# Routing taken off its own stage: one half of the batches beside attention, the other beside stored expert products

### What does this kernel compute?

```python
x = x + tanh(g_xattn) * attention(ctx, layernorm(x))      # softmax over exp features of 120 context rows
y = layernorm(x)
t = einsum('bnd,ed->ben', y, gate_query) / exp(log_temp)
for _ in range(6):                                         # Sinkhorn, per batch
    t = t - logsumexp(t, axis=-2)                          # over the 16 experts
    t = t - logsumexp(t, axis=-1)                          # over the 256 tokens
gates, idx = top_k(exp(t), 32)
h = gelu(expert_in @ w1 + b1); out = h @ w2 + b2           # per expert, on the gathered rows of y
x = x + tanh(g_ffn) * scatter_add(gates * out)
```

### Which lines change?

Routing is one half of the batches at a time (0 to 7, then 8 to 15), and the attention block takes it all in.

- Half 0: six Sinkhorn rounds in 12 quarters of attention's iterations 11 to 14, the top-8 rounds in the next four, the row list in iteration 15. Its transposes use attention's two shared PSUM banks.
- After iteration 15 a fixed list of steps (the window) holds what is left of attention, the six rounds of half 1, and 32 raw steps: the hidden products of experts 0 to 3 for half 0 (four experts times eight slices), which are stored to SBUF before bias and gelu. The weights' w1 part is loaded and split for them, and later that of expert 0 again, with w2.
- The experts are unrolled, with no loop registers. For experts 0 to 3, half 0 starts from the stored products; the order mixes such steps with full steps of the other half. From expert 4 on the order is that of before.
- Tiles that attention no longer needs share their place with the stored products, the rows and the weights.

```diff
+RAW = 4
+SINKHORN_AT = B - 5
+def window_steps():
+    yield from (("fc", 1, 13), ("x2T", 0, 13), ("values", 1, 15), ("logits", 0, 13), ("x2", 1, 13), ("turn", 0, 0),
+                ("fc", 0, 14), ("sums", 0, 15), ("x2T", 1, 13), ("turn", 0, 1), ("raw", 0, 0),
+                ("fc", 1, 14), ("x2", 0, 14), ("raw", 0, 1), ("logits", 1, 13), ("raw", 0, 2),
...
+                ("x2", 1, 15), ("logits", 0, 15), ("raw", 1, 1), ("x2T", 1, 15), ("raw", 1, 2), ("logits", 1, 15))
+    at = M + 3
...
+    for n in range(SINKHORN):
+        yield "shift", n, 0
+        yield from raw_step(at)
+        yield "sum", n, 0
+        yield from raw_step(at + 1)
+        yield "to_n", n, 0
+        yield from raw_step(at + 2)
+        yield "norm", n, 0
+        yield from raw_step(at + 3)
+        if n < SINKHORN - 1:
+            yield "to_e", n, 0
+        at += 4
+    yield "affinity", 0, 0
+
+def sinkhorn(i, c):
+    at = 4 * (i - SINKHORN_AT) + c - 1
+    return (at // 2, at % 2) if 0 <= at < 2 * SINKHORN else (None, None)
...
+            def keep_raw(e, m):
...
+                act.wait_ge(raw_done, M * e + m + 1)
+                act.activation(stash[e][:, m, :], hidden_ps[m % 2][:, :], ACT.Copy).then_inc(raw_kept[0], 1)
...
+            def split_w0_hi(m):
+                if m == 0:
...
+                    act.wait_ge(raw_done, M * RAW)
+                act.wait_ge(w0_in[m % W_RING], 32 * (m // W_RING + 1))
+                act.activation(w_hi[0][:, m, :], w_in[m % W_RING][:, :], ACT.Copy).then_inc(w0_hi_done, 1)
...
+            def raw_step(e, m):
+                u = M * e + m
+                pe.wait_ge(w1_done, u + 1)
+                if m == 0:
+                    pe.wait_ge(rows_done, KD * e + KD)
+                if u < 2:
+                    pe.wait_ge(max_taken, 2 * 4 * B)
+                else:
+                    pe.wait_ge(raw_kept[m % 2], (u - 2) // 2 + 1)
+                for n, (d, w, x) in enumerate((d, w, x) for d in range(KD)
+                                              for w, x in ((w1_hi, x_hi), (w1_hi, x_lo), (w1_lo, x_hi))):
+                    ins = pe.matmul(hidden_ps[m % 2][:, :], w[e % 2][:, m, d * P:d * P + P], x[e % 2][:, d, :],
+                                    start=(n == 0), stop=(n == 3 * KD - 1))
+                ins.then_inc(raw_done, 1)
...
+                    if phase == 0:
+                        route_shift(0, n)
+                        route_sum(0, n)
+                    if phase == 1:
+                        take_to_n(n)
...
+def expert_steps():
...
+    early, late, every = range(M // 2), range(M // 2, M), range(M)
+    order = a(0, every) + b(0, early)
+    for e in range(1, RAW):
+        order += in_turn(b(e - 1, late), a(e, early)) + in_turn(a(e, late), b(e, early))
+    order += b(RAW - 1, late)
+    for e in range(RAW, E):
+        order += a(e, every) + b(e, every)
+    return order
...
-            over(pe, expert)
-            last_out_steps(1)
+            for q in range(len(ORDER)):
+                if q in FULL_NO:
+                    hidden_step(q)
+                if 2 <= q < len(ORDER) - HELD + 2:
+                    out_step(q - 2)
+                if q in TURNS:
+                    turn_rows(*TURNS[q])
```

More of the change, by code:

```diff
@@ L75, in uses @@
+def sinkhorn(i, c):
+    at = 4 * (i - SINKHORN_AT) + c - 1
+    return (at // 2, at % 2) if 0 <= at < 2 * SINKHORN else (None, None)
+def uses(order, kinds):
     table = {}
     for i in ITERATIONS:
-        for step, part, offset, _ in order:
-            if 0 <= i + offset < B:
+        for step, part, offset, c in order:
+            n, phase = sinkhorn(i, c)
+            if step in ("to_n", "to_e"):
+                if phase == ("to_e", "to_n").index(step) and (n > 0 or phase == 1):
+                    table[step, 0, n] = len(table)
+            elif 0 <= i + offset < B:
@@ L79, in uses, with attention_and_routing @@
                 table[step, part, i + offset] = len(table)
-    return table
-A_USE, B_USE, V_USE = uses(A_ORDER), uses(B_ORDER), uses(V_ORDER)
+    for step, part, b in window_steps():
+        if step in kinds:
+            table[step, part, b] = len(table)
+    return table
+A_USE = uses(A_ORDER, ())
+B_USE = uses(B_ORDER, ("fc", "logits"))
+V_USE = uses(V_ORDER, ("x2T", "values"))
 def there(b):
     return 0 <= b < B
-def attention(nc, dram, keep, arena):
+def attention_and_routing(nc, dram, keep, dying, live, arena):
@@ L91, in attention, with sb2 @@
     with ExitStack() as ctx:
         sb = arena.take
+        def sb2(name, shape, dt=F32):
+            return [arena.take(f"{name}{h}", shape, dt) for h in range(2)]
         def ps(name):
@@ L261, in _ @@
                     store_x2(i - 2, 0)
+                if i == B - 2:
+                    for m in range(M):
+                        load_w1(m)
+            for step, part, b in window_steps():
+                if step == "fc" and part == 1:
+                    store_x1(b)
+                elif step == "x2":
+                    store_x2(b, part)
+                elif step == "sums":
+                    spread_recip(b)
+                elif step == "raw" and part + 1 < RAW:
+                    load_w1(M * (part + 1) + b)
+            for m in range(M):
+                load_w0(m)
             for p in range(2):
@@ L347, in _ @@
                             split_max(i + 1, 1)
+            normalise(B - 2)
+            fetch_rows(1)
+            for step, part, b in window_steps():
+                if step == "x2":
+                    inv_std2(b, part)
+                elif step == "normed":
+                    normalise_half(b, 0)
+                elif step == "raw" and part + 1 < RAW:
+                    split_w1_lo(M * (part + 1) + b)
+                elif step == "turn" and b == 1 and part + 2 < RAW:
+                    fetch_rows(part + 2)
+            for m in range(M):
+                split_w0_lo(m)
         @block.scalar
@@ L447, in _ @@
                             take_values(i, 0)
+            exponents(B - 1, 3)
+            for step, part, b in window_steps():
+                if step == "x2T":
+                    take_x2(b, part)
+                elif step == "values":
+                    take_values(b, part)
+                elif step == "turn":
+                    round_rows(part, b)
+                elif step == "raw":
+                    if b % 2 == 0:
+                        keep_raw(part, b)
+                    if part + 1 < RAW:
+                        split_w1_hi(M * (part + 1) + b)
+                elif step == "shift":
+                    route_exp(1, part)
+                elif step == "sum":
+                    route_log(1, part)
+                elif step == "to_n":
+                    route_over_n(1, part)
+                elif step == "affinity":
+                    take_affinity(1)
+            act.preload_act_table_set("gelu_apprx_tanh_and_others")
+            for m in range(M):
+                split_w0_hi(m)
         @block.tensor
@@ L637, in _ @@
                             route(i - 3, 1)
+            scores(B, 0)
+            for step, part, b in window_steps():
+                if step == "fc":
+                    project(b, part)
+                elif step == "x2T":
+                    turn_x2(b, part)
+                elif step == "values":
+                    for half in range(2):
+                        values(b, part, half)
+                elif step == "logits":
+                    route(b, part)
+                elif step == "turn":
+                    turn_rows(part, b)
+                elif step == "raw":
+                    raw_step(part, b)
+                elif step == "to_n":
+                    if part == 0:
+                        pe.wait_ge(exp_done, 2 * 4 * B)
+                    turn_to_n(1, part)
+                elif step == "to_e":
+                    if part == 0:
+                        pe.wait_ge(a_emptied, len(A_USE))
+                    turn_to_e(1, part)
+            pe.wait_ge(recip_done, B)
+            pe.wait_ge(slots_kept[0], 1)
+            turn_slots(1)
         @block.vector
@@ new lines, in keep_slots @@
+            def keep_slots(h):
+                dve.wait_ge(slots_turned[h], 1)
+                for u in range(2):
+                    half = slice(CAP * u, CAP * u + CAP)
+                    for k in range(2):
+                        src = slot_ps[half, k * P:k * P + P].rearrange("p (t q e) -> p q e t", q=2, e=E)[:, u, :, :]
+                        if k == 0:
+                            dve.tensor_copy(slot_row[half, :, 4 * h:4 * h + 4], src)
+                        else:
+                            ins = dve.tensor_scalar(consts[half, :, M + 4 * h:M + 4 * h + 4], src,
+                                                    tanh_f[half, 0:1], None, ALU.mult)
+                ins.then_inc(slots_kept[h], 1)
@@ L787, in route_and_experts @@
-def route_and_experts(nc, dram, keep, arena):
+                    if c == 3 and there(i - 3):
```

(160 more changed lines are left out.)

805 lines of the change are left out of this document (455 added, 350 removed).

### What does the profiler show before the change?

How to read it: one execution, slowest core, us unless ns; L and a number is a source line. 1 busy time by engine, 2 the same in 40 slices (tenths; PEclk the granted TensorE clock), 3 DMA queues, 4 the chain that set the end, 5 groups by cost and what they waited for, 6 DMA issues and landing times.

```text
span 1188.5 us, 24635 instructions
## 1 busy us (share of the span) xinstructions
PE 1100.1 (93%) x9118; PEld 950.0 (80%) x9118; DVE 510.3 (43%) x1047; ACT 696.8 (59%) x1253; POOL 625.4 (53%) x631
## 2 busy tenths in 40 slices
PE   7899999999963179999999999999999999999996
PEld 6667777777741069999999999999999999999995
DVE  4356565565328823343333333433433333334332
ACT  3466656555403336666666666666676666666653
POOL 3134444443210345666775776667667656765634
PEclk8699999999975579999999999999999999999998
DMA  3022222211221223444444444344435444443323
GB/s 88 27 57 77 87 81 78 78 52 62 73 69 35 75 76 69 106 91 88 90 102 87 93 92 99 83 93 102 93 84 91 100 91 89 89 105 84 71 28 36
DMA packets 101572, 94.12 MB, mean 79 GB/s; under 512 B 12288, under 2 KB 95360, under 8 KB 101504
## 3 DMA queue, kind: packets, MB, share of 16 engines
q0 software_dynamic: 24576, 33.57, 17.6%
q1 hardware_dynamic: 76928, 59.63, 16.7%
HBM read 67.73 MB, written 25.43 MB: 78 GB/s over the span
## 4 chain that ended last, share of the span: by engine, by line
PE 58%; issue 4%; DVE 3%; POOL 2%; ACT 1%; DMA 0%; POOLq 0%; ACTq 0%
PE out_ps L1239 28%; PE hidden_ps L1231 27%; PE xT_ps L1218 2%; POOL out_x L936 1%; POOL x_rows L925 1%; POOL w_lo L917 1%; DVE top_at L1105 1%; DVE affinity L1107 0%; DVE top L1101 0%; DVE over_e_max L1069 0%; PE hidden_ps L1195 0%; ACT over_n_exp L980 0%; DVE over_e L1071 0%; PE xT_ps L1200 0%; DVE over_n L1090 0%
## 5 line engine op out<-in xcount | busy, mean ns | idle before, releaser
L1143 DVE TENSOR_TENSOR h_lo<-hidden,h_hi 128x512 fp32r<-128x512 f32 x256 | 196.4, 767 | 476.0 <-ACT h_hi L1021 476.0
L917 POOL TENSOR_TENSOR w_lo<-w_in,w_hi 128x512 fp32r<-128x512 f32 x128 | 181.4, 1492 | 224.2 <-ACT w_hi L968 223.8
L1016 ACT ACTIVATE hidden<-hidden_ps,consts_now 128x512 f32<-128x512 f32 x256 | 176.5, 689 | 209.1 <-PE hidden_ps L1231 206.1
L1239 PE MATMUL out_ps<-w_hi,h_lo 128*128 128x256 f32 x1024 | 289.4, 283 | 0.0
L1239 PE MATMUL out_ps<-w_hi,h_hi 128*128 128x256 f32 x1024 | 288.4, 282 | 0.9 <-DVE h_lo L1143 0.9
L1239 PE MATMUL out_ps<-w_lo,h_hi 128*128 128x256 f32 x1024 | 289.0, 282 | 0.0
L936 POOL DMA_INDIRECT out_x<-o_rows,slot_row x128 | 200.5, 1566 | 62.7 <-issue 32.3
L1231 PE MATMUL hidden_ps<-ex_hi,w_hi 128*128 128x512 f32 x512 | 208.4, 407 | 1.5 <-DVE ex_lo L1137 1.5
L1239 PEld LDWEIGHTS out_ps<-w_hi,h_hi 128*128 128x128 f32 x1024 | 195.0, 190 | 12.3 <-DVE h_lo L1143 1.3
L1239 PEld LDWEIGHTS out_ps<-w_lo,h_hi 128*128 128x128 f32 x1024 | 195.0, 190 | 10.4
L1231 PE MATMUL hidden_ps<-ex_lo,w_hi 128*128 128x512 f32 x512 | 203.2, 397 | 0.0
(11 more groups left out here) (151 smaller groups left out, 1487.9 us busy)
## 6 DMA issues: line engine op xcount, KB each, us to landing
w_in<-in_w SPq DMA_DIRECT2D x256, 128.0 KB, 2.3
recip_rows<-slot_index_scratch SPq DMA_DIRECT2D x64, 128.0 KB, 2.7
x_in<-in_x SPq DMA_DIRECT2D x16, 256.0 KB, 2.8
x_scratch<-x SPq DMA_DIRECT2D x32, 128.0 KB, 1.7
out_x<-x_out SPq DMA_DIRECT2D x16, 256.0 KB, 2.2
b<-in_b SPq DMA_DIRECT2D x16, 128.0 KB, 2.9
x_rows<-x_scratch,slot_row POOLq DMA_INDIRECT x128, 2.8
out_x<-o_rows,slot_row POOLq DMA_INDIRECT x128, 3.8
```

The costliest lines, as they stand in the source:

```text
L917: pool.tensor_tensor(w_lo[odd][:, m, :], w_in[m % W_RING][:, :], w_hi[odd][:, m, :].bitcast(F32), ALU.subtract).then_inc(w_done, 1)
L1016: act.activation(hidden[k % 2][:, :], hidden_ps[k % 2][:, :], ACT.Gelu_apprx_tanh, bias=consts_now[odd][:, r:r + 1]).then_inc(gelu_done, 1)
L1143: dve.tensor_tensor(h_lo[k % 4][:, :], hidden[k % 2][:, :], h_hi[k % 4][:, :].bitcast(F32), ALU.subtract).then_inc(h_done, 1)
L1239: ins = pe.matmul(out_ps[h][t // 2][:, (t % 2) * D:(t % 2) * D + D], x[k % 4][:, t * P:t * P + P], w[odd][:, m, D:2 * D], start=(m == 0 an ...
```

### How long did it take before?

| | before |
|---|---|
| median of 3 | 1185.87 us (1185.09 to 1190.15) |
| the profiled execution | 1190.31 us, span 1188.5 us |
| PE busy | 1100.1 us (93%) |
| ACT busy | 696.8 us (59%) |
| POOL busy | 625.4 us (53%) |
| DVE busy | 510.3 us (43%) |

### What happened to the run time?

Change in run time: +1.4%.

The changed kernel takes 1202.99 us, median of four runs (1202.30 to 1204.36), the kernel before 1187.05 us beside it: 1.0144 times as long, 95% interval 1.0126 to 1.0161. It is slower by 16 us where 46 us of gain were forecast. The profiled execution took 1202.30 us, with a span of 1200.5 us; that of the kernel before, at 1190.31 us, lies above the other four (1185.09 to 1190.15), so the spans differ by 12.0 us and not by 16.

A forecast was written before the change was run, and what follows sets the result against it. PE was taken to bound the experts, with idle time between attention and experts. From 1186 us, 58 of gain (44.5 and 14) and 13 given back (6, 4, 3) made 1141; forecast 1140, range 1122 to 1160.

The forecast's parts named there:

- The two gains: Experts' stage: 44.5 us of hidden products move into PE's idle time; top-8 rounds, list and first fetch take 14 us less.
- Half 0's routing, "an estimate of 6 us": Attention's last iterations: half 0's steps make DVE and ACT wait on each other in order, giving back 6 us.
- The drain, "4 us": Drain of attention: eleven raw products (15 us) exceed PE's idle time there, giving back 4 us.
- The experts, 44.5 us less 3: Experts: 32 hidden products at 1.39 us removed, 44.5 us; first stored steps, bound by ACT and a fallen PE clock, return 3.
- The forecast feared ACT: Experts: the mixed order turns ACT-bound, one half of the way to end slower at 1195 us.
- The chain of half 1's six rounds beside raw products: Behind the last logits: one half has less work but waits in queues behind raw products, left at 42 us.
- The top-8, list and start of the experts: After the six rounds: with one half and stored products to begin with, 17 us in place of 31.
- Unrolling costs nothing: Experts without loop: no cost, since attention is unrolled already and denser in instructions.
- The way in which it could end slower: Attention's end and window: handovers stall in-order queues some 3 us in about 20 quarters, experts turn ACT-bound; 1195 us, slower 0.04.

### Why was the prediction wrong?

**What was forecast.** 1140 us (1122 to 1160): 44.5 us from hidden products moved into idle time and 14 from a shorter way from the top-8 to the first product, less 6 for half 0's routing in attention, 4 for the drain and 3 for the start of the experts. Measured were 1203 us.

**The main cause.** The two gains came in large part, 31.5 and 14.7 us. But attention's end grew by more than both. DVE inverts the softmax sums once a batch, and these reciprocals serve as marks: from the reciprocal of batch 10 to the last logits the kernel before takes 106.9 us and the changed one 164.2. That is 57.4 us more, where 10 were forecast: 22.0 up to the reciprocal of batch 14, 13.6 up to that of batch 15, and 21.8 in the drain behind it. Work that is light by its busy time was put into queues that run strictly in order, on a stretch that sets the end. With half 0's routing left out the kernel took 1180.7 us, 22 less in both time and span; with the loads of w1 issued six raw steps earlier and nothing left out, 1189.6; with both, and POOL's subtractions for experts 1 to 4 left out as well, 1154.3.

**Half 0's routing, "an estimate of 6 us".** This step failed. It went by shares: DVE and ACT 60% busy, PE full. Without this routing the stretch from reciprocal 10 to 14 fell from 90.8 to 70.6 us, so it costs 20.1. Idle time of DVE and ACT is of no use when each handover (DVE's shift, ACT's exp, DVE's sum, ACT's log, DVE's subtraction, PE's transpose and the way back) makes the next engine stand with attention's work behind it. PE's part of it, before and after:

```profile
246.07:314.88 68.81, 68.46 (x959) 53.30 (x960) 36.94 (x93) 38.62 (x76) 25.30 (x46) 1.00 0.20 64
245.05:335.82 90.77, 78.61 (x1002) 59.67 (x994) 62.53 (x172) 47.65 (x111) 27.88 (x50) 0.94 0.19 60
```

PE was busy for 68.5 us of 68.8 before and for 78.6 of 90.8 after: 12 us of new idle time, and 10 us of longer work. The idle time is waits that the kernel before doesn't have there: three for DVE's copy of a round's result out of a shared bank (3.5 us), five for ACT's last step in the other bank (4.0), one there for POOL (1.9), and one for DVE's maxima (1.7). Of the 10 us about half are the rounds' 22 small transposes (5.1 us busy), and about half the granted clock, which had fallen to 0.50, that is 1.2 GHz, behind such waits, as from 324 to 330 us; the second half is an estimate from the mean clock, 0.94 in place of 1.00 over the 90.8 us. The forecast had no term for either. With one Sinkhorn round in place of six the stretch took 81.3 us, so five rounds cost 9.5 us or somewhat more (the run with one round lost some 3.4 us, by estimate, to a fallen clock where the changed kernel did not), and the one left with the top-8 rounds at most 10.7.

**The drain, "4 us".** This step failed too, and by more: 21.8 us from the last reciprocal to the last logits. The 13.6 us in the iteration before it, with half 0's row list, had no term of their own in the forecast. The forecast compared PE's idle time with the 15 us of raw products. It missed the ring through four queues: SP issued a weight load behind a store of x2, ACT waited for the load, POOL for ACT, the norm of the next x2 stood behind POOL's subtraction, and its store closed the ring, 6.2 us a turn. With the loads ahead, ACT's 27.0 us of waits for them went and the stretch fell by 12.0 us, from 46.3 to 34.3; the kernel before takes 24.5. The other 10 us are PE's work: with the loads ahead PE is busy for 26.8 us there, before for 16.7, and idle for 7.5 and 7.8. So the forecast was wrong on the overlap as well: the raw products, 15 us, took up none of the drain's idle time, and only a higher clock on all of PE's work there (0.95 in the mean, 0.72 before) kept the difference at 10. Why the idle time stays is open. Of the 13.6 us before it, only 1.3 went when half 0's routing was left out, and 1.6 when POOL's first fetch of rows was moved behind the norm, which then cost 2.3 further on. By PE's account 7.1 us of it are new idle time and 6.5 longer work, 168 matmuls at a mean clock of 0.75 in place of 159 at 1.00. The row list, the fetch and the weight splits lie in it; which of them carries how much stays open.

**The experts, 44.5 us less 3.** The amount of work taken away was right, but 13.7 us came back by a cause that wasn't named. The forecast feared ACT. In fact DVE's subtraction, 0.69 us as a rule, was twice held for 4.70 us while POOL did three of its own without a gap, and PE waited 3.8 us behind each; beside two of POOL's, a third was held for 3.51 us and PE waited 1.6. These waits make 9.3 us, and the clock fell behind them (0.95 in the mean from 550 to 650 us, 1.00 with POOL's subtractions left out). Without POOL's subtractions for experts 1 to 4 the experts took 717.1 us from the first product in place of 730.8; before they took 762.3. That would be 45.2 us of gain, all of the forecast's, though the kernel before does these subtractions and that run doesn't. The Trainium skill, page "SBUF — State Buffer", section "Who interferes with whom", says that a DVE instruction with two SBUF inputs contends with a GpSimd instruction (POOL here) that reads SBUF, and that the pair of ports they share is an exclusive lock. The trace agrees that one holds the other. DVE's subtraction began on record at 562.82 us, ahead of POOL's three at 563.24, while POOL was still issuing a fetch, and it ended after all three; which of them had the ports when is not shown.

**What was right.** The chain of half 1's six rounds beside raw products: 44.1 us from the last logits to the first top-8, where 42.2 had been for both halves and 42 were taken. The top-8, list and start of the experts: 16.3 us, where 17 were taken. Unrolling costs nothing: from 700 to 1150 us PE is busy throughout, as before. The way in which it could end slower was named, stalls of the fixed queues at each handover, and put at 1195 us, but given 4 chances in 100; its other half, experts bound by ACT, did not come.

**Whether the terms add.** With half 0's routing left out, the loads ahead and POOL's subtractions left out, the kernel took 1154.3 us. That is 49 us below the changed kernel, so these causes carry most of the miss. It is still 14 us above the forecast, although it is without half 0's routing, for which the forecast had counted 6 us. Against the kernel before, the iteration between the last two reciprocals takes 12.3 us more there, which nothing in the forecast stood for, and the drain 8.5 more in place of 4.

### What carries over to other kernels?

Before putting a chain of small steps among the work of a full pipeline, count its handovers, not its busy time, and ask at each what stands behind the waiting instruction in that queue: here six rounds and the top-8 of one half cost 20 us, beside engines that seemed 60% busy. Where a load is issued behind a store in one queue, follow the ring: what does the store wait for, and does that wait for the load? And where DVE and POOL both subtract from SBUF, keep POOL's from bunching ahead of DVE's next one.

### What did the runs show of the hardware?

- Beside three POOL subtractions in a row (3.72 us) one DVE subtraction took 4.70 us in place of 0.69, and with POOL's left out no such hold was left in that stage. In the kernel before, where POOL does at most two in a row (3.1 us), DVE's longest in the experts up to 700 us was 1.82 us.
- Waits of 0.5 to 1.9 us on PE were followed in some places by a stretch at 0.50 of the clock, and in others not. In the changed kernel it stood at 0.50 from 324 to 330 us, behind waits of 1.7 and 1.9 us that ended at 317.1 and 322.7, and with one round left, behind waits of 1.0 and 0.6 us, from 245 to 250 us; after waits of 1.1 and 1.2 us that ended at 266.9 and 270.6 it stayed at 1.00. The product of eight matmuls of 256 columns took 3.78 us at the lower clock in place of 1.89.
